# Two layers of attention, convolution and clustering in fp32: the order of VectorE's work in the cluster stage is changed

### Which function is being tuned?

```python
v = jnp.einsum('bchw,oc->bohw', x, Wv) + bv[None, :, None, None]
f = jnp.einsum('bchw,oc->bohw', x, Wf) + bf[None, :, None, None]
f, v = (fold(split_heads(f)), fold(split_heads(v)))      # one block of 32 x 32 points of one head
centers = pool(f).reshape(b, c, PW * PH).transpose(0, 2, 1)        # max over the 4 quadrants
value_centers = pool(v).reshape(b, c, PW * PH).transpose(0, 2, 1)
cos = jnp.einsum('bmc,bnc->bmn', _l2norm(centers), _l2norm(pts))
sim = jax.nn.sigmoid(sim_beta + sim_alpha * cos)
mask = one_hot of argmax(sim, axis=1)
sim = sim * mask
agg = (jnp.einsum('bnc,bmn->bmc', value2, sim) + value_centers) / (mask.sum(axis=-1, keepdims=True) + 1.0)
out = jnp.einsum('bmc,bmn->bnc', agg, sim)
out = jnp.einsum('bchw,oc->bohw', unfold(out), Wp) + bp[None, :, None, None]
```

### What does the change do?

Three pieces of VectorE's step trade places with a quadrant maximum; no operation is added, removed or resized. The maximum of unit 1 comes behind the chain of the centre norms instead of ahead of it; the maximum of unit 5 comes behind the numerators instead of ahead of them, right before that of unit 6; and the maximum of unit 7 comes ahead of the scaling and clamp of the similarities instead of behind them.

```diff
--- before.py
+++ after.py
@@ -1723,8 +1723,6 @@
                         nc.vector.tensor_reduce(best[:], st, AX.X, ALU.max).then_inc(S["m1"], 1)
                         after(dve, S["m1"], 1, i - 1, 1)
                         nc.vector.tensor_tensor(win[:], st, bb, ALU.is_ge).then_inc(S["won"], 1)
-                    if A:
-                        pool_max(i + 1, n, 1)
                     if Bk:
                         after(dve, S["rcn_sb"], 1, i, 1)
 
@@ -1744,6 +1742,8 @@
                                                            headc[:, f].rearrange("p (h m) -> p h m", m=NC1),
                                                            cnv[:, f].unsqueeze(1).to_broadcast([P, H1, NC1]), ALU.mult)
                         last.then_inc(S["cnbd_sb"], 1)
+                    if A:
+                        pool_max(i + 1, n, 1)
                     if Ck:
                         after(dve, S["won"], 3, i - 1, 1)
 
@@ -1784,8 +1784,6 @@
                     if Bk:
                         after(dve, S["n_rn"], 1, i, 1)
                         nc.vector.tensor_tensor(cos[:], ps_dn[:, 1, :], rn[:], ALU.mult).then_inc(S["cos_sb"], 1)
-                    if A:
-                        pool_max(i + 1, n, 5)
                     if Ck:
                         after(dve, S["at_sb"], 1, i - 1, 1)
                         nc.vector.tensor_scalar(cnt[:], aggt[:, HM:HM + 1], 1.0, None, ALU.add).then_inc(S["cnt_sb"], 1)
@@ -1801,6 +1799,8 @@
                         after(dve, S["nums"], 2, i - 1, 1)
                         nc.vector.tensor_tensor(num[:], num[:], headc[:], ALU.mult).then_inc(S["nums"], 1)
                     if A:
+                        pool_max(i + 1, n, 5)
+                    if A:
                         pool_max(i + 1, n, 6)
                     if Ck:
                         after(dve, S["gg_mm"], 1, i - 1, 1)
@@ -1809,14 +1809,14 @@
                         nc.vector.scalar_tensor_tensor(out=gbd[:], in0=ps_s[:, 0:C].unsqueeze(1).to_broadcast([P, 2, C]), scalar=rc[:],
                                                        in1=odd[:].unsqueeze(2).to_broadcast([P, 2, C]),
                                                        op0=ALU.mult, op1=ALU.mult).then_inc(S["gbd_sb"], 1)
+                    if A:
+                        pool_max(i + 1, n, 7)
                     if Bk:
                         after(dve, S["cos_sb"], 1, i, 1)
                         nc.vector.tensor_scalar(cos[:], cos[:], alpha[:], beta[:], ALU.mult, ALU.add).then_inc(S["zs"], 1)
                         after(dve, S["zs"], 2, i, 1)
 
                         nc.vector.tensor_scalar(z[:, m], cos[:], ZMAX, ZMIN, ALU.min, ALU.max).then_inc(S["zs"], 1)
-                    if A:
-                        pool_max(i + 1, n, 7)
                     if Ck:
                         tt = t - 1
                         for h in range(2):
```

### What did one profiled run look like?

One profiled execution on the slowest core, in us unless ns is written; L12 is line 12 of the kernel. 1 busy time (PEld: TensorE's weight loads), 2 busy tenths in 40 slices (PEclk: granted clock), 3 DMA queues, 4 the chain that ended last, 5 costly groups with the idle time before them and its releaser, 6 DMA issues. The chain is left out here.

```text
span 8652.7 us, 169308 instructions
## 1 busy us (share of the span) xinstructions
PE 7759.4 (90%) x49333; PEld 3819.5 (44%) x49333; DVE 6095.5 (70%) x12076; ACT 4991.5 (58%) x7652; POOL 2037.2 (24%) x2885
## 2 busy tenths in 40 slices
PE   2997999999999999997788979998886999979998
PEld 0333555555555555554222225553222444434444
DVE  6346888888888888886444446665454888868887
ACT  1995777777777777776676642222222444434443
POOL 0002444444444444444333322221000000000000
PEclk9997999999999999999999989999888999989999
DMA  7673334433444344431899989999998122112220
GB/s 272 202 211 103 113 113 126 128 113 114 122 129 116 113 117 129 121 114 64 265 286 271 278 243 311 308 309 289 300 304 239 29 58 58 44 44 58 58 58 29
DMA packets 1122689, 1376.95 MB, mean 159 GB/s; under 512 B 122498, under 2 KB 930626, under 8 KB 1103810
## 3 DMA queue, kind: packets, MB, share of 16 engines
q1 hardware_dynamic: 828592, 1049.24, 42.0%
q0 software_dynamic: 43984, 160.45, 6.7%
q10 hardware_dynamic: 250050, 166.55, 6.0%
HBM read 605.70 MB, written 483.26 MB: 126 GB/s over the span
## 5 line engine op out<-in xcount | busy, mean ns | idle before, releaser
L661 DVE TENSOR_REDUCE at_mx<-at_psS 128x2 f32<-128x512 f32 x2888 | 1920.5, 685 | 475.2 <-PE at_psS L484 443.3
L583 ACT ACTIVATE at_pr<-at_psT 128x1024 f32<-128x1024 f32 x1444 | 1441.8, 1027 | 88.0 <-PE at_psT L494 87.5
L484 PE MATMUL at_psS<-at_ks,at_qs 96*128 96x256 bf16 x5776 | 1121.4, 275 | 21.0 <-DVE at_mx L661 7.2
L494 PE MATMUL at_psT<-at_qs,at_ks 98*128 98x256 bf16 x5776 | 873.4, 273 | 15.0 <-ACT at_pr L583 1.4
L1202 PE MATMUL cv_ps<-cv_hin,cv_band 128*128 128x390 f32 x2304 | 775.7, 496 | 78.8 <-POOL cv_band L1190 70.6
L484 PEld LDWEIGHTS at_psS<-at_ks,at_qs 96*128 96x128 bf16 x5776 | 478.5, 98 | 825.4 <-DVE at_mx L661 393.2
L506 PE MATMUL at_psO<-at_pr,at_vs 128*32 128x256 f32 x11552 | 774.1, 385 | 0.0
L1240 DVE TENSOR_TENSOR cv_z<-cv_d,cv_hin 64x1152 f32<-64x1152 f32 x384 | 549.1, 1430 | 295.6 <-ACT cv_d L1219 289.6
L1630 ACT ACTIVATE cl_fsq<-cl_ps_p 128x512 f32<-128x512 f32 x512 | 303.6, 593 | 690.6 <-PE cl_ps_p L1503 690.5
L1319 PE MATMUL ct_ps<-ct_zin,ct_w 96*96 96x512 f32 x1024 | 540.0, 688 | 143.3 <-DMA ct_uin<-summed 141.6
L744 POOL CAST at_parts<-at_rest 128x512 f32 (+1 forms) x361 | 220.5, 611 | 1751.5 <-DVE at_rest L682 1734.1
(11 more groups left out here) (217 smaller groups left out, 13514.7 us busy)
## 6 DMA issues: line engine op xcount, KB each, us to landing
at_qs<-at_parts SPq DMA_DIRECT2D x2166, 64.0 KB, 2.5
at_ks<-at_parts SPq DMA_DIRECT2D x2166, 64.0 KB, 2.5
cv_hin<-hidden SPq DMA_DIRECT2D x192, 594.0 KB, 5.2
hidden_sum<-cv_z ACTq DMA_DIRECT2D x192, 576.0 KB, 6.9
ct_zin<-hidden_sum SPq DMA_DIRECT2D x126, 768.0 KB, 22.9
hidden<-ex_hida SPq DMA_DIRECT2D x72, 1056.0 KB, 5.5
at_ys<-y_normed POOLq DMA_DIRECT2D x152, 384.0 KB, 6.7
stats_xin<-x SPq DMA_DIRECT2D x24, 2048.0 KB, 7.2
```

What stands on the lines that cost most here:

```text
L484: mm = nc.tensor.matmul(psS[:, u % 2, (h % 2) * TOK:(h % 2 + 1) * TOK], qs[0:KQ, m, h, b * TOK + nt * P:b * TOK + nt * P + P], ks[0:KQ, m, ...
L494: mm = nc.tensor.matmul(psT[:, u % 2, h % 2, kt * TOK:(kt + 1) * TOK], ks[0:KM, m, h, b * TOK + kt * P:b * TOK + kt * P + P], qs[0:KM, m, ...
L583: nc.scalar.activation(pr[:, u].rearrange("p h k n -> p h (k n)"), psT[:, u % 2, :, :], ACT.Exp).then_inc(t_exp, 1)
L661: nc.vector.tensor_reduce(mx[:, 2 * hp:2 * hp + 2, b * 2 + nt], psS[:, u % 2, :].rearrange("p (h k) -> p h k", h=2), AX.X, ALU.max).then_i ...
```

### How fast was the old version?

| what | value |
| --- | --- |
| median of 3 runs | 8668.76 us (8653.19 to 8675.72) |
| the profiled execution | 8654.24 us, span 8652.7 us |
| PE busy | 7759.4 us (90%) |
| DVE busy | 6095.5 us (70%) |
| ACT busy | 4991.5 us (58%) |
| POOL busy | 2037.2 us (24%) |
| 8050 to 8350 us (cluster stage): PE, DVE, ACT busy | 291.08, 262.32, 137.86 us of 300 |
| granted clock, mean of the span | 0.96 |

### What did the forecast say?

TensorE and VectorE were taken to bind each other in the cluster stage; 0.09 + 0.18 - 0.04 = 0.23 us a block, times some 126 steady blocks = 29 us, gave 8640 us, range 8612 to 8674.

### Faster or slower?

Faster: a run takes 0.65% less time than it did.

| | before | after |
| --- | --- | --- |
| median of 10 runs each | 8675.22 us (8653.19 to 8710.18) | 8618.0 us (8603.68 to 8650.66) |
| ratio, 95% interval | | 0.9935 [0.9916, 0.9954] |
| the profiled execution, span | 8652.7 us | 8633.4 us |
| first load of the cluster stage (L1470) starts at | 6663.17 us | 6687.53 us |
| first store of the stage (L1474) to the end of the span, 120 blocks | 1829.4 us | 1785.7 us |

The changed kernel is faster by 0.65%. The two spans differ by only 19.3 us, because the unchanged stages ahead of the cluster stage happened to take 24.4 us longer in the execution that was profiled after. The cluster stage has to be compared with itself: from its first store to the end it is 43.8 us shorter (1829.43 - 1785.67).

The account below looks back on a forecast made before the run.

Parts of the forecast that it names:

- the third move: Scaling and clamp (about 0.7 us) fill VectorE's 0.71 us wait ahead of the residual adds; 0.04 us lost at the edge.
- Centre norms ahead of their maximum: At the centre product (L1546): the 0.26 us stop goes, but only about 0.09 us a block is kept.
- Numerators ahead of their maximum: At the output product (L1597): numerators come some 0.4 us earlier, so the 0.18 us stop a block goes.
- Scaling and clamp behind their maximum: Ahead of the residual adds: work moves between VectorE waits, no cost or gain, except 0.04 us a block lost.
- The strongest way to the other side: VectorE late at gbd and the residual adds: 0.4 us a block lost against 0.27 won, about 8685 us.

### Why the time fell by more than was forecast

The prediction was 8640 us, a gain of 29 us in 0.23 us a block, within 8612 to 8674 us. The time fell from 8675.22 to 8618.0 us. Direction, mechanism and places were right; the terms of the sum were too small. The block became 0.368 us shorter, 1.6 times the forecast. That the whole time stands inside the range, 6 us from its end, is partly luck: it wanders by tens of us from one execution to the next.

**The main cause.** TensorE has the most work in the cluster stage (busy for 291.08 of 300 us before) and stopped for VectorE at two places in each block, for the centre factors and for the numerators; in both a quadrant maximum of about 0.68 us, which TensorE did not yet wait for, stood ahead of a chain that TensorE was about to need. With the maxima behind the chains both stops are gone: 0.34 and 0.25 us a block from start to start. Of these 0.59 us about 0.21 are given back in a new stop for the masked similarities and 0.02 through the third move, and the block is 0.368 us shorter (14.666 to 14.298 us). From the first store of the stage to the end the trace is 43.8 us shorter over 120 blocks.

**Centre norms ahead of their maximum (forecast 0.09 us kept).** Done alone, this kept 0.132 us a block. That VectorE's chain up to the masked similarities would keep its length and hold TensorE back was right: 6.64 us before, 6.65 us after. One VectorE operation of 0.42 us taken out of this chain shows it: with the change that shortened the block by 0.206 us, without the change by 0.004 us. The 0.09 us were the distance by which the weight load of the transposes could come earlier, and it did: it stood 6.79 us behind the start of the residual adds (7803.27 to 7810.06) and now 6.70 us (7818.73 to 7825.43). But the products behind the transposes gained a little more, from 7.19 to 7.07 us (7810.46 and 7825.80), and the forecast did not follow the chain up to them.

**Numerators ahead of their maximum (forecast 0.18 us).** Done alone, this kept 0.254 us a block, ratio 0.9958 [0.9933, 0.9983]; it is two thirds of the gain. Over half of what the forecast missed lies here. That the output factors, now behind two maxima, would still just be in time was right: they end at 7831.18 us, and their product starts at 7831.46 us.

**Scaling and clamp behind their maximum (forecast 0.04 us lost at the edge).** Done alone, no gain (ratio 1.0005 [0.9987, 1.0024], a block 0.012 us longer); beside the other two it costs about 0.021 us a block. The mechanism is the one forecast: the residual adds no longer wait for the last product but for the clamp, and start 0.033 us later on average (1.567 against 1.534 us after the start of that product). The move shifts work from one wait of VectorE into another and is not needed for the gain.

**The step that was mis-sized** is the length of a stop of TensorE, above all that for the numerators: the forecast put in the 0.18 us of idle time that the profile gives for PE, and taking the stop away won 0.254 us. The modelled ends of consecutive matmuls overlap the next start by about 0.07 us: with the change the output product starts at 7829.94 us while the unit ahead of it is listed from 7828.90 for 1.11 us, until 7830.01 us. So the idle time of a real stop is too low by that much, and the two stops, listed with 0.26 and 0.18 us, were 0.34 and 0.25 us. The Trainium skill, in "TensorE: Matmul & The Clock Gate", section "Step-by-step: what each phase is for", says that the drain of one matmul overlaps the fill of the next. Rows of this trace overlap too, but their ends are modelled, so none of them shows the drain itself. For the centre factors the reading of 0.26 us did no harm to the sum, since only the 0.09 us kept went into it. What that move gave back was 0.21 us (0.34 less 0.132), where the forecast had 0.17 us.

**What stays open.** The whole-time ratio stands for 40 to 73 us (0.46 to 0.84% of 8675.22), its middle for 56 us; the trace accounts for 43.8 us, inside the interval. The stages ahead of the cluster stage, the same in both kernels, differed by 24.4 us between the two profiled executions, so the rest is not evidence for a further effect. Why a block of the first image takes 0.06 us longer than one of the second, before and after alike (14.725 and 14.666 us before), is not shown; the averages over the turns put it ahead of the third unit of f, which starts 3.745 us after the start of the last product there and 3.687 us in the second image.

The strongest way to the other side, VectorE late for the last product and for the residual adds and 8685 us, did not come about. The adds now start with no idle time of VectorE ahead of them, so that edge is reached, but at a cost of about 0.02 us a block and not 0.4.

### What carries over to other kernels?

In an in-order engine's program, put an operation whose result has slack behind the chain that another engine will ask for next, then look for the next result that the other engine will reach too early, because the length of the whole chain up to it has not changed. Measure a stop of TensorE from start to start against the same pair of operations without a stop, not by its idle time, and compare the length of a repeated piece of work between two stores where the whole time wanders by more than the gain. An operation is worth taking out where the engine that waits for it has arrived: here one of 0.42 us was worth 0.004 us a block before the change and 0.206 us after it (0.047 and 0.236 us in the first image).

### What did the runs show of the hardware?

- PE busy for 700.00 of 700 us does not mean that TensorE is at its limit: with one operation fewer on VectorE the same blocks of the changed kernel became 0.206 us (1.4%) shorter, and PE was listed as busy for 700.00 us again. The Trainium skill, in "Perfetto Trace Analysis", section "Optimization Strategy", advises to look for the gaps between slices of the engine; here the measurement goes further, since the matmul track had no gap, and the wait that cost time stood among the many gaps of the weight loads (0.18 us at L1560, the transposes of the masked similarities).
- The idle time of the weight loads fell with the two old stops by just what these stops were long from start to start, 0.34 and 0.25 us: for the centre product (L1546) from 0.75 us (in most turns) to 0.41 us, for the output product (L1597) from 1.01 to 0.76 us. That the remaining 0.41 and 0.76 us cost time is shown by no run.
- Within one image the length of a block is a far finer measure than the whole time: the 48 steady blocks of the second image gave 14.666 us in the kernel before and 14.662 us, on another chip, with one operation fewer on VectorE, while whole executions of the kernel before ranged from 8642.2 to 8710.18 us. Like has to be compared with like: in the first image the same two kernels gave 14.725 and 14.678 us.
